# Stores of the experts' result tiles issued by ScalarE instead of SyncE

## What was changed

The step `m_store` goes from SyncE's list to ScalarE's, where each one stands directly behind its `m_out`. The waits of the step and the transfer itself are the same, but now ScalarE waits and issues. All other steps keep their order on every engine. Two lines of the lists stand for the rest:

```diff
     "act": """
-        r_root s_out a_logits s_silu0 m_xt m_xt r_tanh m_silu m_silu m_xt m_xt m_xt s_silu1 m_out m_out m_silu r_exp
+        r_root s_out a_logits s_silu0 m_xt m_xt r_tanh m_silu m_silu m_xt m_xt m_xt s_silu1 m_out m_store m_out
+        m_store m_silu r_exp m_out m_store m_xt m_xt m_xt a_xt m_silu m_silu m_silu m_silu m_out m_store m_out
...
     "sp": """
-        r_store m_xs s_store m_xs m_xs a_load m_xs m_xs m_xs m_w m_store m_w m_store m_w m_store m_xs m_xs m_xs m_w
+        r_store m_xs s_store m_xs m_xs a_load m_xs m_xs m_xs m_w m_w m_w m_xs m_xs m_xs m_w m_w m_w m_w m_w m_xs m_xs
...
         @block.sync
-            def m_store(j):
-                g, r = TILE_GROUP[j], j % W_RING
-                i = j - TILE0[g]
-                sp.wait_ge(y_tile_done, upto(y_tile_done, j, 1))
-                if g >= 2:
-                    gathered_by(sp.wait_ge, FIRST[g - 1])
-                sp.dma_start(ys_dram[g % 2][i * SLOTS:(i + 1) * SLOTS].rearrange("(n p) d -> p n d", p=P), y_tile[:, r]
-                             ).then_inc(ys_stored[r], 16)
...
         @block.scalar
                 act.wait_ge(ys_stored[r], 16 * (j // W_RING))
                 copy(flat(y_tile[:, r]), Z.bank("m_down", j)[:, 0:SLOTS]).then_inc(y_tile_done, 1)
 
+            def m_store(j):
+                g, r = TILE_GROUP[j], j % W_RING
+                i = j - TILE0[g]
+                act.wait_ge(y_tile_done, upto(y_tile_done, j, 1))
+                if g >= 2:
+                    gathered_by(act.wait_ge, FIRST[g - 1])
+                nc.scalar.dma_start(ys_dram[g % 2][i * SLOTS:(i + 1) * SLOTS].rearrange("(n p) d -> p n d", p=P), y_tile[:, r]
+                             ).then_inc(ys_stored[r], 16)
```

More of the change, by code:

```diff
@@ L142 @@
         a_xt a_logits r_tanh s_silu0 s_silu1 r_exp a_xt r_root s_out a_logits s_silu0 r_tanh s_silu1 r_exp a_xt
-        r_root s_out a_logits s_silu0 m_xt m_xt r_tanh m_silu m_silu m_xt m_xt m_xt s_silu1 m_out m_out m_silu r_exp
-        m_out m_xt m_xt m_xt a_xt m_silu m_silu m_silu m_silu m_out m_out m_out m_out m_silu m_xt m_xt r_root m_out
-        a_logits m_xt m_xt m_xt m_silu s_out m_silu m_out m_out m_silu g_exp m_out m_silu m_silu m_xt m_xt m_xt
-        r_tanh m_silu m_silu m_silu s_silu0 m_out m_out m_out m_out m_out m_xt m_xt m_xt m_silu m_xt m_xt r_exp m_out
@@ L147 @@
[L147 to L196, removed]
@@ L197 @@
-        b_v b_gt b_su0 b_su1 b_prob b_u0 b_u1 b_ur0 b_u2 b_pt0 b_u3 b_pt1 b_pt2 b_ur1 b_pv c_u4 c_u5 c_ur2 c_u6 c_u7
-        c_ur3 c_fin
+        r_root s_out a_logits s_silu0 m_xt m_xt r_tanh m_silu m_silu m_xt m_xt m_xt s_silu1 m_out m_store m_out
+        m_store m_silu r_exp m_out m_store m_xt m_xt m_xt a_xt m_silu m_silu m_silu m_silu m_out m_store m_out
+        m_store m_out m_store m_out m_store m_silu m_xt m_xt r_root m_out m_store a_logits m_xt m_xt m_xt m_silu
+        s_out m_silu m_out m_store m_out m_store m_silu g_exp m_out m_store m_silu m_silu m_xt m_xt m_xt r_tanh
@@ new lines @@
+        m_silu m_silu m_silu s_silu0 m_out m_store m_out m_store m_out m_store m_out m_store m_out m_store m_xt m_xt
+        m_xt m_silu m_xt m_xt r_exp m_out m_store m_silu m_silu m_silu s_silu1 m_silu m_out m_store m_out m_store
+        m_out m_store m_out m_store a_xt m_xt m_xt r_root s_out a_logits m_silu m_silu r_tanh m_out m_store m_out
+        m_store s_silu0 s_silu1 r_exp a_xt r_root s_out a_logits s_silu0 s_silu1 r_tanh t_silu r_exp a_xt a_logits
+        t_silu r_root s_out b_xt r_tanh b_route b_v b_su0 b_su1 b_gt s_silu0 s_silu1 r_exp a_xt b_prob b_u0 b_u1
@@ new lines @@
+        a_logits b_ur0 b_pt0 b_u2 b_pt1 b_pt2 b_u3 b_ur1 b_pv c_u4 c_u5 b_xt c_ur2 c_u6 r_root c_u7 c_ur3 b_route b_v
+        b_su0 b_su1 b_gt m_xt m_xt b_prob m_xt c_fin m_silu m_silu b_pt0 m_silu b_pt1 b_pt2 b_u0 b_u1 m_xt m_xt b_ur0
+        b_u2 b_u3 b_ur1 b_pv m_out m_store m_out m_store m_out m_store m_silu m_silu m_out m_store m_xt c_u4 m_silu
+        m_out m_store c_u5 c_ur2 m_xt m_xt c_u6 m_out m_store c_u7 c_ur3 m_silu m_silu m_xt m_xt m_xt s_out c_fin
+        m_out m_store m_out m_store g_exp m_silu m_silu m_silu m_xt m_xt r_tanh m_silu m_silu s_silu0 m_out m_store
@@ new lines @@
+        m_out m_store m_out m_store m_out m_store m_out m_store m_xt m_xt m_xt m_silu m_xt m_xt r_exp m_out m_store
+        m_silu m_silu m_silu s_silu1 m_silu m_out m_store m_out m_store m_out m_store m_out m_store a_xt m_xt m_xt
+        m_xt r_root a_logits m_silu m_silu m_silu m_xt m_xt s_out m_out m_store m_out m_store m_out m_store m_silu
+        m_silu m_out m_store m_out m_store m_xt m_xt m_xt m_silu m_xt m_xt r_tanh m_out m_store m_silu m_silu m_silu
+        m_silu m_xt r_exp m_out m_store m_out m_store m_out m_store m_out m_store a_xt r_root a_logits m_xt m_xt m_xt
@@ new lines @@
+        m_xt m_silu m_silu m_silu s_silu0 s_silu1 m_out m_store m_out m_store m_out m_store m_silu m_silu m_out
+        m_store m_xt m_out m_store m_silu m_xt s_out m_out m_store m_silu m_xt m_xt m_xt m_xt m_silu m_out m_store
+        m_silu m_out m_store m_silu m_out m_store m_silu m_out m_store r_tanh m_out m_store s_silu0 s_silu1 m_xt m_xt
+        m_silu r_exp a_xt m_out m_store m_xt m_xt m_xt m_xt m_silu a_logits s_out r_root m_out m_store m_silu m_silu
+        m_silu m_silu m_xt s_silu0 m_out m_store m_out m_store m_out m_store m_out m_store m_silu t_silu m_xt m_xt
@@ new lines @@
+        m_xt m_out m_store m_silu m_xt m_xt r_tanh m_silu m_out m_store m_silu m_out m_store m_silu m_silu m_xt r_exp
+        b_xt a_xt m_out m_store s_silu1 b_route b_v t_silu r_root b_su0 b_su1 b_gt a_logits m_out m_store m_out
+        m_store m_silu g_exp m_xt m_xt s_out b_prob b_u0 b_u1 m_silu b_ur0 b_u2 b_u3 b_pt0 b_ur1 b_pt1 b_pt2 m_silu
+        b_pv m_out m_store m_out m_store m_out m_store m_xt c_u4 m_silu c_u5 m_xt m_silu m_out m_store c_ur2 c_u6
+        m_xt m_xt m_xt m_silu m_silu c_u7 c_ur3 m_silu m_xt c_fin m_silu b_xt b_route b_v b_gt b_su0 b_su1 m_out
@@ new lines @@
+        m_store m_out m_store t_silu m_out m_store m_out m_store m_out m_store m_xt m_xt b_prob b_u0 b_u1 m_silu
+        m_silu b_ur0 b_u2 b_u3 b_pt0 b_ur1 b_pt1 b_pt2 b_pv m_out m_store m_out m_store m_xt r_tanh m_silu m_xt
+        s_silu0 m_silu s_silu1 r_exp a_xt m_out m_store m_out m_store c_u4 a_logits c_u5 c_ur2 r_root s_out c_u6 c_u7
+        m_xt m_xt m_xt m_xt c_ur3 m_silu c_fin m_silu m_silu m_silu m_xt r_tanh m_out m_store m_silu m_out m_store
+        m_out m_store m_out m_store m_xt m_xt m_xt m_silu b_xt m_out m_store b_route b_v r_exp b_su0 b_gt b_su1 a_xt
@@ new lines @@
+        m_silu r_root t_silu a_logits m_out m_store m_out m_store m_silu m_xt m_xt m_xt b_prob b_u0 b_u1 m_out
+        m_store m_silu b_ur0 b_u2 b_u3 b_pt0 b_pt1 b_pt2 b_ur1 m_out m_store m_silu m_silu b_pv m_out m_store s_silu0
+        g_exp s_silu1 c_u4 c_u5 m_out m_store m_xt m_silu c_ur2 c_u6 c_u7 s_out c_ur3 m_xt m_xt m_xt m_xt m_silu
+        m_silu m_silu m_silu c_fin m_out m_store m_out m_store m_xt m_xt r_tanh b_xt m_out m_store m_out m_store
+        b_route b_v b_gt b_su0 b_su1 m_out m_store m_silu r_exp m_out m_store m_xt m_silu s_silu0 b_prob b_u0 b_u1
@@ new lines @@
+        m_silu m_out m_store m_xt t_silu r_root b_ur0 b_u2 b_pt0 b_pt1 b_pt2 m_out m_store b_u3 b_ur1 s_silu1 b_pv
+        m_silu s_out m_out m_store c_u4 c_u5 c_ur2 c_u6 c_u7 c_ur3 m_xt m_xt m_xt m_xt m_silu c_fin m_silu m_silu
+        m_silu m_xt r_tanh b_xt m_out m_store m_out m_store b_route b_v r_exp b_su0 b_su1 b_gt m_out m_store m_out
+        m_store r_root m_silu m_xt m_xt m_xt t_silu m_silu m_silu b_prob b_u0 b_u1 m_out m_store m_silu b_ur0 b_pt0
+        b_pt1 b_pt2 b_u2 b_u3 b_ur1 b_pv m_out m_store m_out m_store m_out m_store m_xt m_xt c_u4 m_silu m_silu m_out
@@ new lines @@
+        m_store c_u5 m_out m_store c_ur2 c_u6 c_u7 c_ur3 m_xt m_xt m_xt m_silu c_fin m_silu m_silu m_xt m_xt m_silu
+        m_out m_store m_out m_store m_silu b_xt m_out m_store b_route b_v b_su0 b_su1 b_gt m_out m_store m_out
+        m_store m_xt m_xt m_silu m_silu m_xt m_xt m_xt t_silu m_out m_store m_out m_store m_silu m_silu b_prob b_u0
+        b_u1 m_silu b_ur0 b_u2 b_pt0 b_pt1 b_pt2 b_u3 b_ur1 m_out m_store m_out m_store b_pv c_u4 c_u5 c_ur2 m_out
+        m_store c_u6 c_u7 c_ur3 m_xt m_xt m_xt m_xt m_silu m_xt c_fin m_silu m_silu m_silu m_silu m_out m_store m_out
@@ new lines @@
+        m_store m_xt m_xt m_silu b_xt m_out m_store b_route b_v t_silu b_su0 b_gt b_su1 m_out m_store m_out m_store
+        m_out m_store m_silu m_xt m_xt m_xt m_silu b_prob b_u0 b_u1 m_silu b_ur0 b_pt0 b_pt1 b_pt2 b_u2 b_u3 b_ur1
+        b_pv m_out m_store m_out m_store m_out m_store c_u4 c_u5 c_ur2 c_u6 c_u7 c_ur3 m_silu m_xt m_xt c_fin m_out
+        m_store m_silu m_silu m_xt m_xt m_xt m_silu m_silu m_out m_store m_out m_store b_xt m_silu b_route b_v b_gt
+        b_su0 b_su1 m_out m_store m_out m_store m_out m_store m_xt m_xt m_silu b_prob b_u0 b_u1 m_out m_store m_xt
@@ new lines @@
```

(80 more changed lines are left out.)

## What the kernel has to compute

```python
def _L0_ffn_ref(x, Wr, Wg, Wu, Wd, Sg, Su, Sd):
    xt = x.reshape(T, H)
    scores = jax.nn.softmax(xt @ Wr, axis=-1)
    topk_w, topk_idx = jax.lax.top_k(scores, TOP_K)
    topk_w = topk_w / (topk_w.sum(axis=-1, keepdims=True) + EPS)
    g = jax.nn.silu(jnp.einsum('th,ehd->etd', xt, Wg))
    u = jnp.einsum('th,ehd->etd', xt, Wu)
    out_all = jnp.einsum('etd,edh->eth', g * u, Wd)
    gathered = out_all[topk_idx, tok, :]
    out = jnp.sum(gathered * topk_w[..., None], axis=1).reshape(B, S, H)
    shared = jax.nn.silu(x @ Sg) * (x @ Su) @ Sd
    return out + shared
...
x = x + s * g        # g = silu(ffn of the first layer), s = recurrent mixer
...                  # second layer: attention and a second mixture of experts
```

## Baseline

| | |
|---|---|
| time, median of 3 (lowest to highest) | 953.22 us (952.18 to 954.83) |
| time of the profiled execution, its span | 949.89 us, 948.1 us |
| granted TensorE clock, mean over the span | 0.932 of full speed |
| busy: PE / DVE / ACT / POOL | 800.5 / 688.7 / 595.8 / 343.7 us (84% / 73% / 63% / 36%) |
| chain that ended last, by engine | PE 33%, DVE 9%, ACT 7%, issue 5%, DMA 5%, POOL 1%, SPq 1% |
| `w_tile` loads (m_w) | 163, 384 KB each, issued by SP |
| `y_tile` stores (m_store) | 163, 64 KB each, issued by SP, 3.9 us to landing (median) |
| DMA queue q1 (issued by SP) / q0 (indirect, by POOL) | 157.26 MB, 54.7% / 16.79 MB, 5.8% of 16 engines' span |

### One profiled run, no edit

How to read it: one execution, slowest core, us unless ns; L and a number is a source line. 1 busy time by engine, 2 the same in 40 slices (tenths; PEclk the granted TensorE clock), 3 DMA queues, 4 the chain that set the end, 5 groups by cost and what they waited for, 6 DMA issues and landing times.

```text
span 948.1 us, 17290 instructions
## 1 busy us (share of the span) xinstructions
PE 800.5 (84%) x4278; PEld 543.7 (57%) x4278; DVE 688.7 (73%) x1861; ACT 595.8 (63%) x1331; POOL 343.7 (36%) x329
## 2 busy tenths in 40 slices
PE   4878894898999898989989897989898888877875
PEld 3547672456787775656656565656566654444432
DVE  3966676888763478887878786776766578788866
ACT  3677683666765577567775776565756464664835
POOL 2161037850047475016813723251027603501110
PEclk9789997899999999989999798989999989978989
DMA  8566746526788797565767646776677764333302
GB/s 315 177 219 198 226 130 194 165 81 204 208 269 278 231 270 239 141 193 164 235 190 213 182 137 191 226 221 179 202 238 219 209 202 127 112 90 101 102 17 95
DMA packets 135905, 175.15 MB, mean 185 GB/s; under 512 B 16640, under 2 KB 83200, under 8 KB 135808
## 3 DMA queue, kind: packets, MB, share of 16 engines
q1 hardware_dynamic: 127616, 157.26, 54.7%
q0 software_dynamic: 8192, 16.79, 5.8%
HBM read 136.96 MB, written 37.03 MB: 184 GB/s over the span
## 4 chain that ended last, share of the span: by engine, by line
PE 33%; DVE 9%; ACT 7%; issue 5%; DMA 5%; POOL 1%; SPq 1%; DVEq 0%; ACTq 0%; POOLq 0%
PE bank L853 6%; PE bank L815 5%; PE bank L977 3%; PE bank L827 3%; PE bank L943 3%; DMA gates<-gate_scratch 3%; ACT relu L1160 3%; PE bank L931 2%; PE bank L879 2%; DVE routed_in L1497 2%; PE bank L884 1%; PE bank L954 1%; PE bank L917 1%; POOL yg L1566 1%; DVE top L1460 1%
## 5 line engine op out<-in xcount | busy, mean ns | idle before, releaser
L815 PE MATMUL bank<-xg,w_tile 128*128 128x128 f32 x1304 | 171.0, 280 | 20.6 <-DMA w_tile<-weights 8.8
L815 PEld LDWEIGHTS bank<-xg,w_tile 128*128 128x128 f32 x1304 | 157.7, 193 | 37.9 <-issue 23.0
L1552 POOL DMA_INDIRECT xs<-xn,index x128 | 132.0, 1031 | 99.8 <-DVE expert_of L1348 63.0
L1566 POOL DMA_INDIRECT yg<-ys,index x128 | 129.0, 1008 | 74.3 <-DMA ys<-y_tile 34.2
L1581 POOL TENSOR_TENSOR rstd<-var,minus_half 128x4 f32<-128x4 f32 x32 | 37.9, 1183 | 313.0 <-DVE var L1219 312.7
L1160 ACT ACTIVATE relu<-bank 128x512 bf16<-128x512 f32 x192 | 107.6, 604 | 21.9 <-DVE hid L1504 12.1
L1504 DVE TENSOR_TENSOR hid<-relu 128x512 bf16<-128x512 bf16 x192 | 80.8, 432 | 48.9 <-ACT relu L1160 45.0
L1078 ACT ACTIVATE hid_m<-bank 128x256 f32<-128x256 f32 x163 | 61.0, 386 | 79.8 <-PE bank L815 78.6
L1392 DVE TENSOR_TENSOR hid_m<-hid_m,bank 128x256 f32<-128x256 f32 x163 | 63.3, 416 | 55.9 <-ACT hid_m L1078 55.7
L827 PEld LDWEIGHTS bank<-w_tile,hid_m 128*128 128x128 f32 x652 | 84.1, 194 | 20.9 <-issue 16.6
L827 PE MATMUL bank<-w_tile,hid_m 128*128 128x128 f32 x652 | 92.3, 281 | 3.4 <-DVE hid_m L1392 2.0
(11 more groups left out here) (174 smaller groups left out, 1507.2 us busy)
## 6 DMA issues: line engine op xcount, KB each, us to landing
w_tile<-weights SPq DMA_DIRECT2D x163, 384.0 KB
gates<-gate_scratch SPq DMA_DIRECT2D x128, 256.0 KB, 4.4
xs_tile<-xs SPq DMA_DIRECT2D x163, 64.0 KB
ys<-y_tile SPq DMA_DIRECT2D x163, 64.0 KB, 3.9
xs<-clear SPq DMA_DIRECT2D x2, 2496.0 KB, 15.4
x_in<-x SPq DMA_DIRECT2D x16, 256.0 KB, 3.3
shared_kept<-shared SPq DMA_DIRECT2D x16, 256.0 KB, 3.5
state_kept<-state SPq DMA_DIRECT2D x16, 256.0 KB, 4.2
```

The source lines that it names most:

```text
L815: last = matmul(z[:, c * SLOTS:(c + 1) * SLOTS], w_tile[:, r, c * P:(c + 1) * P], xg[:, j % XG_RING], start=True, stop=True)
L1552: nc.gpsimd.indirect_dma_start(out=xs_dram[g % 2], out_offset=bass.IndirectOffsetOnAxis(ap=at, axis=0), in_=xn0[:, b % XN, n, :], in_offse ...
L1566: nc.gpsimd.indirect_dma_start(out=yg[:, b % 2, c, n, :], out_offset=None, in_=ys_dram[g % 2][0:rows], in_offset=bass.IndirectOffsetOnAxis ...
```

## Expected

The prediction took TensorE as the full engine in the expert-tile stretch, 635 of 722 us. From 953 us it added 25 for ScalarE's issues and waits and took off 8 for earlier gathers and loads: 970 us, 80% range 948 to 990.

## Timing with the edit

The edit cost 1.1% of the run time.

| | before | after |
|---|---|---|
| time, median of 4 (lowest to highest) | 952.7 us (951.63 to 954.83) | 962.8 us (961.17 to 965.56) |
| profiled execution, its span | 949.89 us, 948.1 us | 962.04 us, 960.2 us |
| granted TensorE clock, mean | 0.932 | 0.936 |

The ratio is 1.0106, 95% interval 1.0075 to 1.0137: the change makes the kernel about 10 us slower.

The account below looks back on a forecast made before the run.

Parts of the forecast that it names:

- ScalarE pays 163 times 0.47 us, and a third reaches the end, 25 us: Expert tiles: 163 stores cost ScalarE 60 us of issue plus 16 us of wait; about 25 us of 76 lengthens the kernel.
- TensorE stops soon after a late ScalarE: Expert tiles: each passes ScalarE three times; TensorE's in-order program with eight banks soon stops when ScalarE is late; no separate size.
- SP's freed list gives little back, 8 us: SP's queue without stores: earlier gathers and loads give back 8 us; weight loads mostly wait for a copy too.
- the way to the other side: ScalarE's idle time absorbs nearly all issues, gathers and loads come earlier: about 12 us off, 941 us; faster given 0.22.

Follow-up runs that it names:

- ScalarE's side alone: Kernel before, stores still on SP; behind each result copy ScalarE also waits for it and issues a small constant transfer: 972.93 us against 951.63, ratio 1.0224.

## Looking back

### Why the kernel became slower, as forecast, and where the forecast went wrong

**Main cause.** The kernel went from 952.7 to 962.8 us because each store was issued by ScalarE directly behind the copy that it waits for. With this chain (copy, wait, issue, next operation) the time from a result copy's start to ScalarE's next operation has a median of 0.72 us over the 163 tiles, where it was 0.45 us. Issuing the stores from ScalarE one step later, with everything else as changed, took 948.9 us against 950.9 for the kernel before: the loss is gone. What the changed kernel shows is a net: putting ScalarE's wait and issue into the old kernel, with the stores still on SP, cost 21 us, of which the changed kernel, with its shorter SP list, shows only 10.

**"ScalarE pays 163 times 0.47 us, and a third reaches the end, 25 us": the sum came near, its terms did not.** ScalarE's side alone measured 21 us. But the forecast added 60 us of issue (0.368 us each) and 16 us of wait (0.1 us each) as if each cost by itself. With ScalarE only waiting behind each copy the old kernel took 953.2 us and with ScalarE only issuing a small transfer there 953.5, against 951.6: 0.2% and 0.4% more by the ratios, against 2.2% for both. Per store, the mean time from copy to next operation grew by 0.10 us with the wait alone, as forecast, by 0.07 with the issue alone, and by 0.27 with both, 44 us in all instead of 76. About half of that reached the end (21 us), not a third. So the 25 us came near partly by luck: a cost per store that was too high, times a share that was too low and had no row behind it. The step that was wrong took the issue's 368 ns as time lost to ScalarE's computing in any place. ScalarE's queue runs ahead of its arithmetic: without the wait, an issue at 565.88 us lay inside an activation that ran from 565.72 to 566.35 us, and 45 of the 54 us of issues ran beside other work. Behind the wait none of it did.

The Trainium skill bears on this in "Perfetto Trace Analysis", section "DVE / Act Engine Instruction": beside the sequencer it names an event-wait FIFO and an execution FIFO ahead of ScalarE's engine. The overlap just told agrees with it.

**"TensorE stops soon after a late ScalarE": right.** TensorE's idle time before the experts' matmuls grew by 8.3 us (first product) and 4.2 us (second product), together 12.5 us, where the span grew by 12.1; its wait for the result copies went from 2.5 to 10.1 us. What the first product waits for is the copy of its transposed input, which follows a result copy on ScalarE: such waits went from 3.7 to 20.7 us. The clock has no part in it: 0.95 of full speed in that stretch in both traces, which is near the 2.4 GHz level.

**"SP's freed list gives little back, 8 us": near in size; the way is not shown.** The forecast expected the gain from GpSimd's gathers and the loads behind the old stores, and discounted the weight loads, since they wait for a copy as well. The gathers' wait for stores fell by only 4.6 us (34.2 to 29.6). The gain itself is seen in two differences: the changed kernel is 11 us better than the old one with ScalarE's wait and issue added, and filling SP's list again with small transfers at the stores' old places took the changed kernel to 966.9 us, 5 to 9 us more; each is uncertain by some 5 us. TensorE's wait for weight tiles fell from 8.8 to 0.4 us, but that does not explain the gain. With ScalarE's wait and issue added and SP's list unchanged it was 2.0 us already, because TensorE itself was late, and with the list filled again it was 0.6 us. With the stores one step later, where ScalarE is hardly late, it was 1.3 us, so there the shorter list does bring the weights in time; yet that kernel was only 2 us below the kernel before, which is not clear of noise. Through which wait the shorter list gives its gain stays open. The stores' move to a queue of their own, q10, was not separated from it.

The Trainium skill says in "DMA: Bandwidth & Descriptors", section "Issuing engines are not separate DMA queues", that issuing from several engines only saves the time on the sequencer that initiates the transfer. These runs agree that the issuing list is worth something, 5 to 11 us here; they add that the list which takes the issue over can lose more than that.

**The forecast of 970 us was 7 us too high** since the cost was put 4 us too high and the gain some 3 us too low (8 against the 11 by which the changed kernel beats ScalarE's side alone); the way to the other side, ScalarE's idle time absorbing nearly all, needed the issues to lie beside other work, which their place directly behind the copy rules out.

### What to carry to other kernels

Don't place a transfer in a computing engine's list directly behind the operation whose result it sends: the wait for its own result empties the engine, and the issue then runs beside nothing. One step between them was enough here: 1.1% over the kernel before became 0.2% under it, which is not clear of noise. Before moving a store to another engine, look at two things in the trace: whether the old queue's loads are ever waited for (8.8 us for weights here, though little of it showed in the time), and whether the new engine has a step to put between.

### What the runs showed of the hardware that was not expected

- A wait and an issue that cost 0.2% and 0.4% by themselves cost 2.2% together, in 163 places.
- An issue on ScalarE's queue can start before the operation listed ahead of it does: with no wait, the transfer listed behind a copy was issued at 565.88 us and the copy started at 566.73 us. In 55 of the 163 places the issue came before its copy's start, and all 163 issues started while ScalarE computed.
- The issue took 326 ns on ScalarE's queue and 368 ns on SP's for the same 64 KB store (medians).
- Two copies in a row on ScalarE overlap a little: the input copy started at 254.29 us and the result copy ahead of it ended at 254.40. With a wait and an issue between them the second one started 0.45 us behind the end of the first.
